# Two causal attention stages: when GpSimd's statistics, the wide copy of v and ScalarE's logarithm are issued

**Profile.** The page is one execution under the profiler, slowest core; times in us unless marked ns, Lnnn a source line. Parts: engine busy times, 40 slices in busy tenths (PEclk is TensorE's granted clock), DMA queues, the critical chain, the costliest instruction groups (busy, mean ns, idle before and its releaser), DMA issues. The chain is left out here.

```text
span 5601.8 us, 103204 instructions
## 1 busy us (share of the span) xinstructions
PE 4716.7 (84%) x38998; PEld 2859.7 (51%) x38998; DVE 3201.9 (57%) x6585; ACT 2851.2 (51%) x5789; POOL 1495.0 (27%) x2262
## 2 busy tenths in 40 slices
PE   4888888884747499999999999669999999999964
PEld 2666666662313255555555555455555555555544
DVE  5777777774544355565555556236555555565622
ACT  3666766662424255555555555225555555555521
POOL 3111111101343423333323232012233332333200
PEclk9999998897879689999999999669999999999966
DMA  1100000000000000000000000000000000000002
GB/s 27 22 2 2 2 2 2 2 2 3 1 1 0 0 1 2 2 2 2 2 2 1 2 2 2 5 0 2 2 2 1 2 2 2 2 2 2 2 4 46
DMA packets 348178, 22.43 MB, mean 4 GB/s; under 512 B 346388, under 2 KB 347700, under 8 KB 347700
## 3 DMA queue, kind: packets, MB, share of 16 engines
q1 hardware_dynamic: 347700, 16.03, 3.9%
HBM read 7.88 MB, written 6.42 MB: 3 GB/s over the span
## 5 line engine op out<-in xcount | busy, mean ns | idle before, releaser
L549 DVE TENSOR_REDUCE L3a_mx<-L3a_r 128x1 f32<-128x512 f32 (+4 forms) x1344 | 773.6, 628 | 425.3 <-PE L3a_r L413 418.3
L549 DVE TENSOR_REDUCE L2a_mx<-L2a_r 128x1 f32<-128x512 f32 (+4 forms) x1344 | 772.9, 627 | 419.7 <-PE L2a_r L413 412.5
L413 PE MATMUL L3a_r<-L3a_vT,L3a_qT 32*128 32x512 f32 (+3 forms) x3488 | 919.7, 538 | 30.0 <-ACT L3a_e L512 17.3
L413 PE MATMUL L2a_r<-L2a_vT,L2a_qT 32*128 32x512 f32 (+3 forms) x3488 | 912.0, 533 | 27.4 <-ACT L2a_e L512 14.7
L392 PE MATMUL L3a_r<-L3a_qT,L3a_vT 32*128 32x512 f32 (+4 forms) x3488 | 785.0, 518 | 15.4 <-ACT L3a_e L512 11.2
L392 PE MATMUL L2a_r<-L2a_qT,L2a_vT 32*128 32x512 f32 (+4 forms) x3488 | 777.4, 513 | 15.6 <-ACT L2a_e L512 11.2
L512 ACT ACTIVATE L3a_e<-L3a_r 128x512 f32<-128x512 f32 (+3 forms) x1344 | 668.2, 569 | 192.0 <-PE L3a_r L392 187.4
L512 ACT ACTIVATE L2a_e<-L2a_r 128x512 f32<-128x512 f32 (+3 forms) x1344 | 667.1, 569 | 185.6 <-PE L2a_r L392 181.4
L413 PEld LDWEIGHTS L3a_r<-L3a_vT,L3a_qT 32*128 32x128 f32 x3488 | 404.1, 192 | 189.4 <-DVE L3a_mx L549 97.2
L413 PEld LDWEIGHTS L2a_r<-L2a_vT,L2a_qT 32*128 32x128 f32 x3488 | 398.8, 190 | 186.9 <-DVE L2a_mx L549 97.2
L1438 POOL TENSOR_SCALAR win_xw<-win_xr,win_rs,win_sh 32x343 f32<-32x343 f32 (+7 forms) x432 | 186.0, 445 | 946.9 <-DVE win_sh L1307 946.8
(11 more groups left out here) (359 smaller groups left out, 7600.8 us busy)
## 6 DMA issues: line engine op xcount, KB each, us to landing
L2a_qT<-L2a_nm SPq DMA_DIRECT2D x768, 0.5 KB, 2.0
L3a_qT<-L3a_nm SPq DMA_DIRECT2D x768, 0.5 KB, 2.0
T<-in_x SPq DMA_DIRECT2D x16, 384.0 KB, 3.8
out<-T SPq DMA_DIRECT2D x16, 384.0 KB, 4.0
win_mq<-win_nmt SPq DMA_DIRECT2D x256, 3.1 KB, 1.7
win_msk<-in_L_conv_pos_emb SPq DMA_DIRECT2D x49, 0.2 KB
L2a_qT<-L2a_nm SPq DMA_DIRECT2D x32, 0.2 KB, 1.8
L3a_qT<-L3a_nm SPq DMA_DIRECT2D x32, 0.2 KB, 1.8
```

Source lines behind the costliest of these rows:

```text
L413: return nc.tensor.matmul(bank_of(x)[:, o:o + c1 - c0], QT_[g0:g0 + C, img % 2, q0:q0 + P], VT[g0:g0 + C, img % 2, c0:c1], start=start, st ...
L549: return nc.vector.tensor_reduce(to, frm, AX.X, ALU.max)
```

**Old kernel.**

| | us |
|---|---|
| median of 3 runs | 5601.22 (5593.69 to 5619.05) |
| profiled execution, its own time | 5603.53 |
| its span | 5601.8 |
| TensorE busy over the span | 4716.7 (84%) |
| VectorE busy | 3201.9 (57%) |
| ScalarE busy | 2851.2 (51%) |
| GpSimd busy | 1495.0 (27%) |
| mean granted clock of TensorE | 0.893 |

**Computes.**

```python
t = _to_tokens(x)                                    # (16, 3136, 32)
t = t + _L2_attn_ref(_ln_t(t), L2_attn_W_Q, L2_attn_W_K, L2_attn_W_V)
t = t + _L2_ffn_ref(_ln_t(t), ...)
t = t + _L3_attn_ref(_ln_t(t), L3_attn_Wq, L3_attn_Wk, L3_attn_Wv)
t = t + _L3_ffn_ref(_ln_t(t), ...)

def _ln_t(v, eps=1e-05):
    m = jnp.mean(v, axis=-1, keepdims=True)
    s = jnp.var(v, axis=-1, keepdims=True)
    return (v - m) / jnp.sqrt(s + eps)

def attention(embeddings, W_Q, W_K, W_V):            # the same in both layers
    scores = jnp.einsum('bqd,bkd->bqk', embeddings @ W_Q, embeddings @ W_K) / jnp.sqrt(32.)
    masked = jnp.where(causal[None, :, :], scores, -jnp.inf)
    return jnp.einsum('bqk,bkd->bqd', jax.nn.softmax(masked, axis=-1), embeddings @ W_V)
```

**Patch.** Only times in the list of work are changed, and one wait is added that keeps the statistics in order. For the image after next, `res` goes from bank 74 to bank 43 of the running image, its logarithm from 78 to 55, and the wide copy from 82 to 62. For the image that has just ended, `out` goes from bank 20 to bank 28 of the next one, and its logarithm from 24 to 42. The transposes and queries of the next image go to earlier batches. GpSimd waits for its last variance before it begins new statistics.

```diff
         for f in range(NJ):
-            at = (img - 1) * PER + (6, 16, 26, 38, 52, 66, 80)[f]
+            at = (img - 1) * PER + (4, 12, 20, 28, 38, 48, 58)[f]
             if img == 0:
                 at = min(max_time(max_at(0, f)) - 8, 2 * f - 20)
             else:
                 at = min((x[0] for x in BATCHES), key=lambda t: abs(t - at))
             timed += [(at, ("vT", img, f)), (at + 4, ("q", img, f))]
-        vr = (img - 2) * PER + 82 if img > 1 else (img - 1) * PER + 1 if img else -LEAD - 20
+        vr = (img - 2) * PER + 62 if img > 1 else (img - 1) * PER + 1 if img else -LEAD - 20
         v = (img - 1) * PER + 14 if img > 1 else vr
-        timed += [(vr - 8, ("res", img)), (vr - 4, ("rs", img)), (vr, ("vr", img)), (v, ("v", img))]
-        out = score_at(img, NJ) + LAG + 14
-        timed += [(out, ("out", img)), (out + 4, ("ors", img))]
+        timed += [(vr - 19, ("res", img)), (vr - 7, ("rs", img)), (vr, ("vr", img)), (v, ("v", img))]
+        out = (img + 1) * PER + 28
+        timed += [(out, ("out", img)), (out + 14, ("ors", img))]
@@
                 def squares(x, t, mean, centred):

                     wide = [P, NT, C]
+                    if STAT[x]:
+                        pool.wait_ge(var_ready, STAT[x])
                     step(nc.gpsimd.tensor_tensor(mean[:, :, None], *channel_sum(t), ALU.add))
```

**After the run.** The kernel now needs 3.2% less time.

| | before | after |
|---|---|---|
| median of 4 runs, us | 5610.14 (5593.69 to 5621.98) | 5429.73 (5421.14 to 5439.18) |
| ratio of times | | 0.9681, 95% interval 0.9648 to 0.9714 |
| span of the profiled execution, us | 5601.8 | 5437.5 |
| mean granted clock of TensorE | 0.893 | 0.905 |

A forecast was written before the change was run, and what follows sets the result against it. TensorE was taken to bound both attention stages. Savings of 1.5 + 3.4 + 0.8 = 5.7 us an image, over about 14 images and 2 layers, gave 160 us, taken as 145: 5456 us, range 5400 to 5545.

The forecast's parts named there:

- TensorE bounds the stage: Both attention stages: TensorE busy 95.78 of 100 us, VectorE 57.05; only what makes TensorE wait or run slower counts.
- The wait at the image's border: Logarithm for the next image: ScalarE idles 3.75 us, TensorE 1.48; clock loses 3.4 us; both should go.
- the idle term: Next image's logarithm: TensorE's own stop of 1.48 us, entered as 1.5 us an image.
- The other logarithm: The result's logarithm, in 3080 to 3084: TensorE loses about 0.8 us an image, clock unchanged.
- no fall of the clock: At the result's logarithm, TensorE's granted clock was said not to fall, so no clock loss was counted.
- The sums fit in 12 to 14 banks: GpSimd's sums take 9.4 us, about 8 banks of 1.2 us; at 12 to 14 banks the logarithm follows them.
- 31 waits: ScalarE ahead of logarithms, waiting for GpSimd's variance: 31 times and 140.9 us in one layer, about 4.5 us each.
- The wide copy at a new place: The wide copy leaves the image's border; the prediction credited this with no gain.
- 15 us were taken off for a wait that might come back: ScalarE and VectorE run close behind TensorE, so part may return as another wait; 160 us became 145 us.
- the sum is 160 us: Both attention layers: 1.5 + 3.4 + 0.8 = 5.7 us an image, times about 14 images and 2 layers.
- The danger: Mid-image masks queue behind sums; TensorE loses 3 us an image and its clock, giving 5685 us; slower: 0.04.

**Why the prediction was right.**

It said 5456 us, 5400 to 5545, and faster by over 0.5% with 0.88; the kernel took 5429.73 us, 180 us less than the 5610.14 us of the kernel before. Run side by side on one chip the two differed by 164 us.

- **The main cause.** The statistics of an image take 9.4 us on GpSimd, and ScalarE came to the logarithm 4 score banks, some 5 us, behind their start. It stood still 4.2 us at each of 29 logarithms of a layer, and its exponentials stopped with it. So TensorE, busy 95.78 us of 100, ran out of free PSUM banks, and its granted clock fell around the wait; of what an image saves in the end, 3.5 us is clock and 1.9 us idle time. With the distance from sums to logarithm widened to 12 and 14 banks and nothing else changed, the kernel took 5443.68 us where it had taken 5595.53, which is 152 us. With sums, wide copy and transposes at their new places and the distances back at 4 banks it took 5739.87 us. Side by side on one chip the whole change gave 164 us (ratio 0.9701) and this variant 154 us (ratio 0.9739).
- **TensorE bounds the stage, so only its stops and its clock count.** Right. Over 13 images of one layer its idle time fell from 37.6 to 13.6 us while the busy times of VectorE, ScalarE and GpSimd stayed within 2.1 us. ScalarE's idle time ahead of its exponentials even rose by 87 us over the layer.
- **The wait at the image's border costs 1.5 us idle and 3.4 us of clock, 137 us in all.** Right in sum: with this wait alone taken away the kernel was 144 us faster; an image idled 1.1 us less and lost 3.5 us less to the clock. Both terms were read from one image and used for 28, and that they came so close is partly luck. In six of the 28 images TensorE's record shows no stop at this wait, and its clock was low for longer instead: in one of them, with ScalarE idle from 2940.63 to 2944.38, the windows of 4 us from 2940 on read 0.72, 0.50 and 0.50, which is 5.1 us of clock. So the idle term was too large by 0.4 us an image. The larger part of the price of a 3.75 us wait was what the clock did around it. In the image that the prediction read, the granted clock was 0.52 and 0.63 in the two windows of 4 us behind it. The Trainium skill says in "TensorE: Matmul & The Clock Gate", section "What's actually happening", that the gate knows just two levels, 1.2 and 2.4 GHz. The trace agrees: with both logarithms back at 4 banks in the kernel after, two windows on end read 0.50, and readings such as 0.63 are windows that hold some of each. Its section "HAM oscillation — how this bites in real kernels" describes a fall that comes back with each tile because of a DMA wait; here it came back with each image, behind a wait of ScalarE.
- **The other logarithm costs 0.8 us idle and no clock, 22 us.** Too small. With this wait alone taken away the kernel was 39 us faster (0.9893 to 0.9942 of the time before); 0.8 us an image was idle time, as read, and 0.6 us was clock. The step that failed here is "no fall of the clock". The window that it rested on showed an image where the clock stayed at 1.00; in another image it was 0.71 at the same place, and it fell there in 9 of 28. One image was read for all of them, and the clock does not do the same in each.
- **The sums fit in 12 to 14 banks.** Right: ScalarE found the variance ready at all but the first logarithm of the layer, ahead of any score, and the last, behind all scores. The "31 waits" held those two, 19.7 us that no change of these distances touches; the 4.5 us for one was 4.2. For the size of the sums, the Trainium skill's "GPSIMD Engine Reference", section "Elementwise — side-by-side cycle accounting", has about 2.6 cycles for each element at two inputs. By that, and by the 1.2 GHz that its section "1. Specifications" gives for GpSimd, 800 elements would be an estimated 1.73 us; the trace has 1.52 to 1.54 us for each of the 128x800 steps, and the measurement decides.
- **The wide copy at a new place was given nothing.** Right, within what could be measured. It waited less for the last transposes (83.4 us in a layer before, 35.8 after), but the kernel with only the distances widened took 91.9 us an image, as the kernel after did; their medians were 10.4 us apart and their intervals overlap slightly.
- **15 us were taken off for a wait that might come back.** This missed: no new wait came. TensorE's waits for VectorE's maxima are 10.6 us in 13 images before and after. With the term left out the sum is 160 us, beside 180 and 164 us in the two comparisons. By the traces an image saved 1.9 us of idle time where the sum had 2.3, 3.5 us of clock where it had 3.4, and 0.8 us that is in neither term, so 6.2 us in place of 5.7.
- **The danger: the diagonal masks queue on GpSimd behind sums in the middle of an image, and TensorE waits for them.** It did not come: in 13 images no wait of TensorE names GpSimd, before or after. What could have cost much at the new places was another thing: with the logarithms back at 4 banks there, the kernel took 5739.87 us, 310 more. TensorE idled 5.84 us of a 6.19 us wait of ScalarE, and it went on for only 1.5 us after ScalarE stopped, where at the border it went on for 3.2 us. The forecast of that run, 5520 to 5600 us, took the idle time of one place for that of another, and so fell 140 us short.

**What to carry to other kernels.**

When an engine that only feeds the bounding one must wait for a slow chain elsewhere, measure the chain (here 9.4 us) and place the consumer that far behind its start, in units of the pipeline's own step (1.2 us a bank, so 8 banks and some margin; 12 and 14 were run here, and nothing between 4 and 12). Price such a wait by the bounding engine's idle time and its granted clock in the windows around it, and read both over many periods: here a wait of under 4 us cost 1.1 us idle and 3.5 us of clock an image on average. The idle time carries over to no other place, since it depends on how much work the bounding engine has in hand when its partner stops.

**What the runs showed of the hardware.**

TensorE's granted clock fell around all 28 of ScalarE's 3.75 us waits in the kernel before. In one image TensorE stopped for 1.48 us and the clock was 0.52 and 0.63 over the next 8 us; in another its record shows no stop, and the clock was 0.72, 0.50 and 0.50 in windows of 4 us, the first of which lies ahead of the logarithm. So a stop in the record is not what goes ahead of every fall, and why the clock fell earlier in those images is open. With this wait gone the two windows behind the same logarithm, in an image of that kernel, read 1.00. The 0.8 us stop at the other logarithm was followed by 1.00 in one image and 0.71 in another, and by a fall in 9 of 28.

The savings in clock did not add up: removing the first wait returned 3.5 us an image, removing the other 0.6 us, and removing both 3.3 to 3.6 us in four traces, with 1.0 to 1.3 us an image still lost at other places.
